# A routed expert layer on one core: expert 0's fourth group written out, the last group given a stage of its own

### Which function is being tuned?

```python
# x: 8 x 512 tokens of 512 numbers; 8 adapters of rank 16; 8 experts, hidden size 256, two experts per token
c = x @ W_base.T + b_base + 2.0 * sum_e cond[e] * (x @ A[e].T) @ B[e].T
logits = cosine(c, centroids) + c @ w_route.T
gates = softmax(logits kept where they are among the top 2, else -inf)
h = gelu(c @ w1[e] + b1[e])                 # for each expert e
out = x + sum_e gates[e] * (h @ w2[e] + b2[e])
```

### What does the change do?

Groups 0 to 3 are now written out, and `later_groups` starts with group 4. In the written-out part the two scatters of group 1 stand ahead of the gathers of group 4, and gather 5 behind the scatters of group 2. On TensorE the lists of the later experts are made behind group 3's up products and group 4's transposes. VectorE's work is put in a new order to match: the index of the gather of group 4 is taken without waiting for the later experts' lists, which now come before that of group 5, and `starts` is computed later. On ScalarE a Gelu of one column stands behind the last Exp, and the first Gelu of group 2 ahead of four list steps. Expert 0 gets at least five groups, the last expert at least four. The last group of all runs in `last_stage`: it gathers and transposes nothing for later groups, and its neighbour's down products and scaling stand ahead of its up products and Gelu.

```diff
-                with eng.Fori(first + 2 if e else EARLY, last) as g:
+                with eng.Fori(first + 2 if e else EARLY + 1, last - 1 if e == E - 1 else last) as g:
                     stage(g, e, 2)
                 first = last
-            return first
+            last_stage(last - 1, E - 1)
+            return last
...
             for a in range(2):
                 gather(3, a)
             for a in range(2):
+                scatter(1, a)
+            for a in range(2):
                 gather(4, a)
-            for a in range(2):
-                scatter(1, a)
+
+            for a in range(2):
+                scatter(2, a)
+            for a in range(2):
+                gather(5, a)
...
+            def last_stage(g, e):
+                for a in range(2):
+                    scatter(g - 1, a)
...
             power(B - 1)
+            act.activation(gelu_ready[:], b1_sb[:, 0:1], ACT.Gelu)
             for a in range(2):
                 scale(0, a)
...
+            for a in range(2):
+                scale(1, a)
+
+            for f in range(FC):
+                gelu(2, f, 0)
             for t in range(TB):
                 col_times_token(B - 1, t, slice(1, E))
             for a in range(2):
-                scale(1, a)
-
-            for f in range(FC):
-                gelu(2, f, 0)
+                hidden_high(2, a)
             for a in range(2):
                 gathered_high(3, a)
-            for a in range(2):
-                hidden_high(2, a)
...
+            def last_stage(g, e):
+                for a in range(2):
+                    scale(g - 1, a)
+                for f in range(FC):
+                    gelu(g, f, e)
+                for a in range(2):
+                    hidden_high(g, a)
+
+            for a in range(2):
+                scale(2, a)
+            for f in range(FC):
+                gelu(3, f, 0)
+            for a in range(2):
+                gathered_high(4, a)
+            for a in range(2):
+                hidden_high(3, a)
...
+            col_one_hot(last, others)
+            for a in range(2):
+                add_bias(1, a, 0)
+            for t in range(2):
+                row_one_hot(last, t, others)
+            for a in range(2):
+                keep(3, a)
+            for a in range(2):
+                hidden_low(2, a)
+            for a in range(2):
+                gathered_low(3, a)
+            for t in range(2, TB):
+                row_one_hot(last, t, others)
+
             vec.wait_ge(chosen_summed, B + 1)
             step = stepper(tiles_step, 0)
...
-            step(vec.tensor_scalar(tiles_i[:, 0:1], tiles_i[:, 0:1], float(EARLY + 1), -2.0, ALU.max, ALU.add))
+            step(vec.tensor_scalar(tiles_i[:, 0:1], tiles_i[:, 0:1], float(EARLY + 2), -2.0, ALU.max, ALU.add))
+            step(vec.tensor_scalar(tiles_i[:, E - 1:E], tiles_i[:, E - 1:E], 4.0, None, ALU.max))
...
-            col_one_hot(last, others)
-            for t in range(2):
-                row_one_hot(last, t, others)
-            for a in range(2):
-                add_bias(1, a, 0)
-            for t in range(2, TB):
-                row_one_hot(last, t, others)
-            for a in range(2):
-                keep_gates(3, a)
-            for a in range(2):
-                gathered_low(3, a)
-            for a in range(2):
-                hidden_low(2, a)
+            for a in range(2):
+                add_bias(2, a, 0)
+            for a in range(2):
+                keep_gates(4, a)
+            for a in range(2):
+                gathered_low(4, a)
+            for a in range(2):
+                hidden_low(3, a)
             vec.wait_ge(listed, B)
...
             vec.wait_ge(lists_placed, 16)
             for a in range(2):
-                next_index(3, a)
+                next_index(4, a)
...
             for a in range(2):
                 turn_rows(3, a)
+            for a in range(2):
+                down(2, a, 0)
+
+            up(3, 0)
+            for a in range(2):
+                turn_rows(4, a)
             make_lists(B - 1, range(1, E))
...
+            def last_stage(g, e):
+                for a in range(2):
+                    down(g - 1, a, e)
+                up(g, e)
```

More of the change, by code:

```diff
@@ L104, in adaln_moe @@
         scatter_ix = [sb(ctx, f"scatter_ix{a}", [P, 1], I32) for a in range(2)]
+        gelu_ready = sb(ctx, "gelu_ready", [P, 1], F32)
         early_from = sb(ctx, "early_from", [P, 1], F32)
@@ L289, in halves, with later_groups @@
             return wide.rearrange("p (h c) -> p h c", h=2)
-        def later_groups(eng, stage):
+        def later_groups(eng, stage, last_stage):
             eng.wait_ge(starts_step, 1)
@@ L481, in stage @@
                     scatter(g - 1, a)
-            g = later_groups(pool, stage)
+            def last_stage(g, e):
+                for a in range(2):
+                    scatter(g - 1, a)
+            g = later_groups(pool, stage, last_stage)
             for a in range(2):
@@ L487, in _ @@
             for a in range(2):
-                pool.wait_ge(gathered[a], 16 * (g + 2))
+                pool.wait_ge(gathered[a], 16 * (g + 1))
         @block.scalar
@@ L641, in _ @@
                 weights_high(NT - 2 + t, TB - 2 + t, B - 1)
-            for t in range(TB):
-                col_times_token(B - 1, t, slice(1, E))
             for a in range(2):
@@ L648, in _ @@
                 gelu(2, f, 0)
+            for t in range(TB):
+                col_times_token(B - 1, t, slice(1, E))
+            for a in range(2):
+                hidden_high(2, a)
             for a in range(2):
                 gathered_high(3, a)
-            for a in range(2):
-                hidden_high(2, a)
             def stage(g, e, place):
@@ L663, in stage @@
                     scale(g - 1, a)
-            g = later_groups(act, stage)
+            def last_stage(g, e):
[13 more added lines that the diff above has]
+                hidden_high(3, a)
+            g = later_groups(act, stage, last_stage)
             for a in range(2):
@@ L1116, in stage @@
                         weights_low(*chunk)
-            g = later_groups(vec, stage)
+            def last_stage(g, e):
+                for a in range(2):
+                    add_bias(g - 1, a, e)
+                for a in range(2):
+                    hidden_low(g, a)
+            g = later_groups(vec, stage, last_stage)
             for a in range(2):
@@ L1307, in stage, with last_stage @@
                     down(g - 1, a, expert_before(e, place))
-            g = later_groups(pe, stage)
+            def last_stage(g, e):
+                for a in range(2):
+                    down(g - 1, a, e)
+                up(g, e)
+            g = later_groups(pe, stage, last_stage)
             for a in range(2):
```

### What does the profiler show before the change?

The page is one execution under the profiler, slowest core; times in us unless marked ns, Lnnn a source line. Parts: engine busy times, 40 slices in busy tenths (PEclk is TensorE's granted clock), DMA queues, the critical chain, the costliest instruction groups (busy, mean ns, idle before and its releaser), DMA issues.

```text
span 473.0 us, 10705 instructions
## 1 busy us (share of the span) xinstructions
PE 418.7 (89%) x3096; PEld 384.2 (81%) x3096; DVE 303.0 (64%) x802; ACT 247.5 (52%) x593; POOL 221.9 (47%) x181
## 2 busy tenths in 40 slices
PE   3999999999999997769798989989989989889960
PEld 2999999999999996658697877878868878779840
DVE  2445879889788987915475664756746756655640
ACT  2445655455565367514556656556556656546450
POOL 0011211101201544155567767677667776676672
PEclk9999999999999999869899999999989999989995
DMA  7467676686776754368878878877778687797784
GB/s 247 174 213 219 199 246 218 209 245 228 231 205 202 247 144 97 73 141 184 168 138 145 156 129 157 154 126 156 117 148 146 136 166 120 152 143 136 134 154 64
DMA packets 37699, 78.85 MB, mean 167 GB/s; under 512 B 10256, under 2 KB 10640, under 8 KB 37024
## 3 DMA queue, kind: packets, MB, share of 16 engines
q0 software_dynamic: 16512, 39.64, 46.0%
q1 hardware_dynamic: 21152, 38.79, 26.3%
HBM read 50.90 MB, written 35.78 MB: 183 GB/s over the span
## 4 chain that ended last, share of the span: by engine, by line
PE 42%; DMA 28%; issue 10%; DVE 10%; ACT 3%; POOL 2%; SPq 1%; POOLq 1%; ACTq 0%; DVEq 0%
PE ps_xc L1134 20%; DMA rows<-xc_rows,gather_ix 15%; DMA out<-y_out,scatter_ix 10%; PE ps_rows L1242 3%; PE ps_y L1126 2%; PE ps_y L1127 2%; PE ps_y L1128 2%; ACT y_out L615 2%; DVE row_hot L807 2%; PE ps_lora L1126 2%; DMA bias_col<-in_base_bT 2%; PE ps_lora L1127 1%; PE ps_lora L1128 1%; POOL out L424 1%; DVE y_raw L1009 1%
## 5 line engine op out<-in xcount | busy, mean ns | idle before, releaser
L424 POOL DMA_INDIRECT out<-y_out,scatter_ix x70 | 114.4, 1635 | 59.2 <-ACT y_out L615 26.5
L416 POOL DMA_INDIRECT rows<-xc_rows,gather_ix x76 | 77.7, 1023 | 44.3 <-issue 20.8
L1126 PE MATMUL ps_hid<-g_hi,w_hi 128*128 128x256 f32 x288 | 81.7, 284 | 0.6 <-DVE g_lo L994 0.6
L1127 PE MATMUL ps_hid<-g_lo,w_hi 128*128 128x256 f32 x288 | 81.5, 283 | 0.0
L1128 PE MATMUL ps_hid<-g_hi,w_lo 128*128 128x256 f32 x288 | 81.5, 283 | 0.0
L1242 PE MATMUL ps_rows<-ident,rows 128*128 128x128 f32 x296 | 45.4, 287 | 23.8 <-DMA rows<-xc_rows,gather_ix 22.8
L1126 PE MATMUL ps_y<-w_hi,h_hi 128*128 128x512 f32 x144 | 62.6, 435 | 2.8 <-DVE h_lo L1001 2.1
L1009 DVE TENSOR_TENSOR y_raw<-ps_y,b_sb 128x512 f32<-128x512 f32 x72 | 49.6, 690 | 16.3 <-PE ps_y L1128 16.1
L1242 PEld LDWEIGHTS ps_rows<-ident,rows 128*128 128x128 f32 x296 | 32.2, 143 | 33.9 <-issue 25.5
L1127 PE MATMUL ps_y<-w_lo,h_hi 128*128 128x512 f32 x144 | 59.6, 414 | 0.0
L1128 PE MATMUL ps_y<-w_hi,h_lo 128*128 128x512 f32 x144 | 59.3, 412 | 0.0
(11 more groups left out here) (149 smaller groups left out, 826.5 us busy)
## 6 DMA issues: line engine op xcount, KB each, us to landing
x_in<-in_xT SPq DMA_DIRECT2D x32, 256.0 KB, 4.3
w_raw<-in_weights SPq DMA_DIRECT2D x16, 512.0 KB, 4.6
xc_rows<-xc SPq DMA_DIRECT2D x32, 256.0 KB, 2.3
out<-in_x SPq DMA_DIRECT2D x30, 256.0 KB, 3.9
b_sb<-in_b SPq DMA_DIRECT2D x8, 256.0 KB, 4.7
rows<-xc_rows,gather_ix POOLq DMA_INDIRECT x76, 4.3
out<-y_out,scatter_ix POOLq DMA_INDIRECT x70, 5.0
base_nat<-in_base_w SPq DMA_DIRECT2D x1, 1024.0 KB, 5.1
```

The source lines that it names most:

```text
L416: pool.indirect_dma_start(rows[a][:], None, xc_rows[0:EARLY_BATCHES * TB * P, :] if early else xc_rows, bass.IndirectOffsetOnAxis(ap=gathe ...
L424: pool.indirect_dma_start(out, bass.IndirectOffsetOnAxis(ap=ix[a][:, 0:1], axis=0), y[a][:], None, compute_op=ALU.add).then_inc(scattered[ ...
L1126: pe.matmul(dst, sta[0], mov[0], start=start, stop=False)
L1127: pe.matmul(dst, sta[0], mov[1], start=False, stop=False)
```

### How long did it take before?

| quantity | value |
|---|---|
| median of 3 runs | 475.51 us (470.89 to 476.62) |
| the profiled execution's own time | 474.85 us |
| its span | 473.0 us |
| TensorE matmul busy | 418.7 us, 89% of the span |
| VectorE busy | 303.0 us, 64% |
| ScalarE busy | 247.5 us, 52% |
| GpSimd busy | 221.9 us, 47% |
| mean granted TensorE clock | 0.961 |

### What happened to the run time?

Slower: a run takes 1.1% more time than it did.

The changed kernel takes 480.12 us, the median of 20 runs (476.64 to 485.93); the kernel before takes 475.75 us beside it (20 runs, 470.89 to 479.28). The ratio is 1.011, with a 95% interval of 1.0082 to 1.0138: the change costs 1.1%, some 5 us. The profiled execution has a span of 478.3 us, against 473.0. All ratios here go by the executions in the chip's faster state alone, so they are not quite the quotients of the medians (here 1.009).

What follows compares the result with a forecast made beforehand. It took two stretches where TensorE waits for gathered rows, head and tail, as what the change acts on. 475.5 - 1.5 (head) - 2 (tail) = 472 us, 466 to 476 in 8 of 10 cases.

Steps and rivals of the forecast that it cites:

- the tail: Last stage: without the unneeded transposes and their copies, the last scatter's issue at 462.50 comes about 2 us sooner.
- then stand open between its up and down products: Last group: its Gelu and split stand uncovered on TensorE, so the tail gains no more than about 2 us.
- The head: First groups: group 4's gather no longer waits for the later experts' lists, group 5's does; gain about 1.5 us.
- the new minimum of five adds none: Expert 0: it already has five groups, so the new minimum adds no group.
- a wait that moves from group 4's rows to group 5's: Head: TensorE's wait for gathered rows, 3.33 us at group 4 before, falls to group 5 instead.
- The sums of the later experts' lists: Head: list sums, at 199.87 us before, estimated at 203 to 207 us behind group 3's products and group 4's transposes.
- The path between the two: Head: from list sums to group 5's up products, about 15.4 us, which puts those products at 218.5 to 222.5.
- only shift: The 30 groups between head and tail move in time, and the change acts only on the two ends.
- The early Gelu: Head: the earlier Gelu table is included in the head's gain of about 1.5 us, with no size of its own.
- The head's gain: Group 5's products come sooner: about 1.5 us, between -1 and +5, including the earlier Gelu table.
- the rival: Late lists make group 5 wait 4 us longer, open Gelu eats the tail's gain: 479 us; no chance of its own.

Runs made afterwards that it cites:

- the tail alone: The kernel before with only the change's last stage, its head as before the change: 474.39 us, ratio 1.0087 to the kernel before.

### Why was the prediction wrong?

**The main cause.** The change made the kernel 1.1% slower because, in the stage of the last group (group 35), ScalarE's queue has the scaling of its neighbour (group 34) ahead of the last group's Gelu. That scaling may not fill its buffers before the scatters of group 33, which read them, have landed: the first, issued at 451.30 us, released it at 456.22. Meanwhile the Gelu could not start, and TensorE stood idle for 5.34 us ahead of the last down products. With the Gelu put in front and nothing else changed, the idle time was 1.55 us and the ratio to the kernel before 1.0001 (0.9965 to 1.0037) in place of 1.011. With the order kept and the scaling given buffers of its own, the ratio was 0.9989 (0.9964 to 1.0015). With TensorE's order put back instead, nothing was regained (1.0108). The last stage alone, put into the kernel before, brought the loss (1.0087), the changed head alone did not (0.9993). The Trainium skill, "PSUM — Partial Sum Buffer", section "Engine vs sequencer instructions", says that "ScalarE/VectorE/GpSimdE queues are strict FIFO"; this trace agrees, as the Gelu started at 459.33 us, only behind the second of the scalings, which had waited 3.46 and 1.58 us.

**The step that failed: the tail.** The prediction had the last scatter's issue come "about 2 us sooner", and said of the last group's Gelu and split only that they "then stand open between its up and down products". Measured from group 33's second bias addition, the issue came 3.8 us later (19.03 us behind it, 15.24 before). The prediction counted the work that went away (transposes, their copies, a gather) and the Gelu's own length, but did not read what the scaling in front of it waits for, though the kernel's text shows it: a count of scatters that have landed.

**The second loss inside it.** After the idle time the twelve last down products ran at the lower clock level: the granted clock was 0.52 of 2.4 GHz, about the lower level of 1.2 GHz, between 461.2 and 466.0 us, and a step took 0.43 us; behind 1.55 us of idle time, with the Gelu in front, it was 1.00 and 0.23 us. Twelve steps make 12 x 0.20 = 2.4 us at most; some of the last ran at the full level again. Idle time and clock together put the last bias addition 5.1 us later than with the Gelu in front (16.65 against 11.52 us behind that of group 33). Not all of it shows at the end, because with the Gelu in front the last four scatters queue up on GpSimd.

**Why dropping useless work gave no gain that shows.** The transposes that no group needs were real: in the kernel before, TensorE spent 1.9 us on them and on the wait for their rows, from the end of the last group's up products at 450.05 us to the next down products at 451.94. But there TensorE also had other work to do while ScalarE and VectorE made the Gelus and their high and low parts: the last group's up products and these transposes ahead of the neighbour's down products, the transposes and the neighbour's down products ahead of the last ones. It waited for neither Gelu. With the neighbour's down products in front of the up products it does. Once the Gelu no longer stood behind the scaling, TensorE still idled 0.95 us in the middle of the neighbour's down products and 1.55 us ahead of the last ones, each time for the low part of a Gelu's result; with buffers of their own for the scaled rows it was 0.58 and 1.55 us. TensorE's timeline in the kernel before:

```profile
449.77 0.28 PE L1128 MATMUL ps_hid<-g_hi,w_lo 128*128 128x256 f32 x1
450.77 1.42 PE L1242 MATMUL ps_rows<-ident,rows 128*128 128x128 f32 x8 [0.71 <-DMA rows<-xc_rows,gather_ix]
451.94 0.48 PE L1126 MATMUL ps_y<-w_hi,h_hi 128*128 128x512 f32 x1
```

So the last bias addition came 11.52 and 11.15 us behind that of group 33, in the three kernels with the old end 9.56 to 10.91: the waits that the new order opened took the whole gain, not a part of it. This is read from the traces. No kernel dropped the transposes and kept both old orders, so whether that alone gains is open.

**The head.** That expert 0 has five groups already, so that the new minimum of five adds none, was right: TensorE's matmul time is 418.7 us in both. The forecast of a wait that moves from group 4's rows to group 5's was right as well. The sums of the later experts' lists were put at 203 to 207 us and came at 207.47; the up products of group 5 were put at 218.5 to 222.5 us and came at 224.21, 2.4 us later than before (221.78). The path between the two was taken over from the kernel before as 15.4 us and took 16.7: the index came 4.46 us behind the sums (before 3.54) and the transposes 5.53 us behind the index (before 4.53). The lower clock level behind the wait does not explain it, as a down product took 0.43 us there in both. The other groups do not "only shift", as the prediction had it: groups 4 to 7 took longer with the new head in every profile (25.0 us in the changed kernel, 22.6 before). The early Gelu did move ScalarE's table load of 1.28 us forward (181.36 for 185.25 us) and group 1's Gelu with it (185.70 for 186.55).

**The head's gain.** It was put at 1.5 us, between -1 and +5. The changed head alone measured 0.9993 (0.9963 to 1.0022), no gain that can be told from none. With the lists made 3.4 us earlier in the same head the kernel measured 0.9946 (0.9914 to 0.9978), by the median of all its runs 0.9975. So earlier lists seem to bring back a part of the gain; how much is open, and over all its runs it is hardly clear of none.

**The range and the rival.** The prediction was 472 us, 466 to 476, and the measured 480.12 us lies outside it. The way to slower that it named (group 5 waiting 4 us longer, the open Gelu eating the tail's gain, 479 us) came near the time by luck. The tail's gain was indeed eaten, 1.55 us of it ahead of the last group's down products, which the prediction had named. But the head alone cost nothing that can be measured; the loss came from the landing that the scaling waits for, which the prediction does not name.

### What carries over to other kernels?

When work is moved within an engine's queue, write down for each piece what it waits for, the landing of a DMA that still reads its output buffer above all, and look at what then stands behind that wait. A piece that the last product needs goes ahead of a piece that waits for a transfer, or that piece gets buffers of its own. Work that is taken away pays only if nothing else leaned on it: here the order without the transposes left waits for Gelu results open that up products and transposes had covered, and a head that came 11.6 us sooner at one group had lost it by the next, which waited for lists made later.

### What did the runs show of the hardware that was not expected?

An indirect scatter of 128 rows that adds to the output keeps its source buffer busy for long: issued at 451.30 us, landed by 456.22, with the page's median at 5.0 us. TensorE's granted clock after a wait differed much: 0.52 behind 5.34 us of idle time and 1.00 behind 1.55 us, each ahead of the last down products. Waits of about 2 us had both outcomes: behind 2.03 us at 226.79 us in the kernel before, a down product took 0.43 us, while in the changed kernel, with a wait of 1.98 us ahead of 252.04 us, the granted clock was 1.00 from 252 to 256 us. And the stretch between group 8 and group 33, whose code is the same in all kernels, took from 180.5 us (the tail alone, bias additions 261.22 to 441.67) to 186.9 us (the changed kernel, 261.49 to 448.35) in single profiles, more than the whole effect under study; why was not tried.
